# Max over the gate-up product: piece order, PSUM source, late stores, first codes by thirds, and eleven extra matmuls

**Trace summary.** The page is one execution under the profiler, slowest core; times in us unless marked ns, Lnnn a source line. Parts: engine busy times, 40 slices in busy tenths (PEclk is TensorE's granted clock), DMA queues, the critical chain, the costliest instruction groups (busy, mean ns, idle before and its releaser), DMA issues.

```text
span 966.4 us, 13027 instructions
## 1 busy us (share of the span) xinstructions
PE 890.5 (92%) x4712; PEld 478.1 (49%) x4712; DVE 655.9 (68%) x771; ACT 423.2 (44%) x448; POOL 3.0 (0%) x12
## 2 busy tenths in 40 slices
PE   8999999999999999999999999970059999999998
PEld 7999994444444444444444444430024444444443
DVE  2349869655667455288998799559977777775511
ACT  1112325223223232398897862239865545444000
POOL 0000000000000000000000000000000000000000
PEclk9999999999999999999999999995569999999999
DMA  8999972643574433789999545999977899987221
GB/s 330 377 406 323 323 247 99 173 154 123 176 255 131 130 120 122 231 328 421 416 393 374 206 173 213 425 420 358 418 300 265 300 334 347 344 312 287 87 87 65
DMA packets 81587, 255.89 MB, mean 265 GB/s; under 512 B 32082, under 2 KB 32082, under 8 KB 77458
## 3 DMA queue, kind: packets, MB, share of 16 engines
q1 hardware_dynamic: 46066, 198.72, 55.0%
q10 hardware_dynamic: 35488, 56.77, 16.8%
HBM read 175.51 MB, written 73.66 MB: 258 GB/s over the span
## 4 chain that ended last, share of the span: by engine, by line
PE 90%; DMA 6%; ACT 3%; DVE 1%; issue 1%; ACTq 0%; POOL 0%; SPq 0%; DVEq 0%
PE bank L739 17%; PE bank L740 17%; PE bank L741 17%; PE bank L686 12%; PE bank L774 7%; PE bank L776 7%; PE bank L775 7%; DMA up_ring<-up_scratch 3%; PE bank L672 2%; ACT umag L635 2%; PE wt_bank L774 1%; PE bias_bank L774 1%; PE wt_bank L775 1%; PE wt_bank L776 1%; PE bias_bank L775 1%; PE bias_bank L776 1%
## 5 line engine op out<-in xcount | busy, mean ns | idle before, releaser
L550 ACT ACTIVATE stage<-bank 128x512 f32<-128x512 f32 x192 | 112.3, 594 | 224.8 <-PE bank L741 173.6
L774 PE MATMUL bank<-wt_down,o_even 128*128 128x512 f16 x192 | 74.0, 385 | 66.0 <-DVE o_even L1207 66.0
L998 DVE TENSOR_REDUCE tile_max<-stage 128x1 f32<-128x1536 f32 (+1 forms) x62 | 108.4, 1748 | 34.8 <-ACT stage L550 31.7
L739 PE MATMUL bank<-xq_head,wt_up 128*128 x336 | 127.4, 379 | 1.0 <-ACT stage L550 1.0
L739 PE MATMUL bank<-xq_head,wt_gate 128*128 (+1 forms) x336 | 127.4, 379 | 0.3 <-DVE xq_head L985 0.3
L740 PE MATMUL bank<-xq_head,wt_up 128*128 x336 | 127.3, 379 | 0.0
L741 PE MATMUL bank<-xq_head,wt_up 128*128 x336 | 127.3, 379 | 0.0
L740 PE MATMUL bank<-xq_head,wt_gate 128*128 (+1 forms) x336 | 127.3, 379 | 0.0
L741 PE MATMUL bank<-xq_head,wt_gate 128*128 (+1 forms) x336 | 127.3, 379 | 0.0
L686 PE MATMUL bank<-xt,w_ring 128*128 128x128 f32 x1024 | 121.8, 278 | 0.1
L686 PEld LDWEIGHTS bank<-xt,w_ring 128*128 128x128 f32 x1024 | 119.4, 195 | 0.4 <-issue 0.4
(11 more groups left out here) (164 smaller groups left out, 1285.2 us busy)
## 6 DMA issues: line engine op xcount, KB each, us to landing
up_ring<-up_scratch SPq DMA_DIRECT2D x60, 768.0 KB, 7.1
w_ring<-in_L_cond_W_dram SPq DMA_DIRECT2D x32, 1024.0 KB, 6.6
gate_scratch<-stage ACTq DMA_DIRECT2D x32, 768.0 KB, 3.4
gate_ring<-gate_scratch SPq DMA_DIRECT2D x32, 768.0 KB, 9.1
up_scratch<-stage ACTq DMA_DIRECT2D x32, 768.0 KB, 7.7
product_scratch<-prod_ring SPq DMA_DIRECT2D x19, 768.0 KB, 7.9
back_ring<-product_scratch SPq DMA_DIRECT2D x19, 768.0 KB, 12.7
gate_even<-gate_scratch SPq DMA_DIRECT2D x16, 768.0 KB, 7.7
```

The costliest lines, as they stand in the source:

```text
L550: nc.scalar.activation(stage[:, q % 2, n % PIECE_TILES, :], psum[n % BANKS][:, :], ACT.Copy)\
L739: nc.tensor.matmul(bank[:, :], w_hi, x_hi, start=(k == 0), stop=False)
L774: nc.tensor.matmul(bank, o_hi, wt_down[:, 0, k, :], start=(k == 0), stop=False)
L998: V.tensor_reduce(tile_max[:, side, bass.ds(Q * i + q, 1)], stage[:, q % 2, :, :].rearrange("p t c -> p (t c)"), AX.X, ALU.max, apply_abso ...
```

**Timings so far.**

| what | us |
|---|---|
| three timed runs, median | 966.4 |
| the profiled execution, its own time / its span | 968.2 / 966.4 |
| busy: PE, DVE, ACT | 890.5, 655.9, 423.2 |
| last matmul of the up product starts | 644.78 |
| maximum of the last tile (line 1005) starts, of its staged copy | 645.83 |
| up step: reduction starts, GpSimd's result is used (lines 1078, 1082) | 646.87, 647.54 |
| product step: the same two | 706.50, 708.64 |
| signs times codes of piece 0 (line 1190), in between, after 1.07 of waiting for ScalarE | 707.76 to 708.72 |
| up load commands of the ring issued (line 410, 30 of them) | 626.65 to 693.45 |
| VectorE busy from 712 to 966 (254 us), PE busy in the same stretch | 154.17, 250.75 |

**Task.**

```python
def act_qdq(x):                       # 16-bit codes; the step needs the maximum over the whole tensor
    qmax = 2.0 ** 15 - 1.0
    scale = max(max(abs(x)) / qmax, 1e-12)
    return clip(round(x / scale), -qmax - 1.0, qmax) * scale

x0 = x                                # 32 x 128 x 512, f32
x = einsum('bsd,bdh->bsh', x, cond_W[ids]) + cond_b[ids][:, None, :]
x = act_qdq(x)
up = act_qdq(x @ lpbq_dequant(w_up).T)        # 512 -> 1536
gate = act_qdq(x @ lpbq_dequant(w_gate).T)    # 512 -> 1536
sig = fixed_qdq_u16(sigmoid(gate))
gate = act_qdq(gate * sig)
o = act_qdq(gate * up)
return x0 + o @ lpbq_dequant(w_down).T        # 1536 -> 512
```

**Change tried.** Pieces are taken in the order 2 to 27 (loaded), 28 and 29 (read from the six PSUM banks), 30 and 31 (staging), 0 and 1 (loaded). The last six tiles of the up product go to two other PSUM banks in turn, so that the first six stay. The maximum of the last tile is read from PSUM, and its copy comes after it. The load ring has a seventh slot. The stores of pieces 30 and 31 are issued on the sync queue behind the ring's loads. The first gate pieces are loaded earlier. The steps are made with one operation fewer between GpSimd's result and the factor, and two scalar products are made earlier. Signs and codes of piece 0 are made in a head of 512 and a tail of 1024 columns, the head ahead of the last two magnitudes; VectorE multiplies them by thirds. Eleven matmuls whose result is overwritten run on PE once 31 of the 32 maxima are made. In the first chunk the sign product of the next piece comes after a piece's split.

```diff
@@ -36,6 +36,11 @@
 MSLOTS = 4
 ACT_MAG = 3
 TURNED = 7
+LOCAL = 4
+LOADED = PIECES - LOCAL
+UP_SLOTS = (5, 0, 1, 2, 3, 4, 6, 5, 0, 1, 2, 3, 4, 6, 5, 0, 1, 2, 3, 4, 6, 5, 0, 1, 2, 6, 3, 4)
+EVEN_AT, ODD_AT = 21, 22
+WARM = 11
 
 ACT_QMAX = 32767.0
 W_QMAX = 7.0
@@ -103,6 +108,7 @@
         xq_last = place("xq_last", R + 48 * K, [1, KH, 2, CHUNK], f16)
 
         up_ring = place("up_ring", R, [AHEAD, PIECE], f32)
+        up_extra = place("up_extra", R + 48 * K, [1, PIECE], f32)
         umag = place("umag", 96 * K, [MSLOTS, PIECE], i16)
         junk = place("junk", 108 * K, [2, PIECE], bf16)
 
@@ -161,17 +167,34 @@
 
             return (k + RING) % AHEAD
 
-        def up_slot(p):
-
-            return (p + AHEAD - 1) % AHEAD
+        def up_place(p):
+
+            slot = UP_SLOTS[p]
+            return up_ring[:, slot, :] if slot < AHEAD else up_extra[:, slot - AHEAD, :]
+
+        def up_before(p):
+
+            return max((i for i in range(p) if UP_SLOTS[i] == UP_SLOTS[p]), default=None)
+
+        def up_count(p):
+
+            return 16 * UP_SLOTS[:p + 1].count(UP_SLOTS[p])
 
         def max_piece(k):
 
-            return (k - 2) % PIECES if k < 2 else k if k < PIECES - 2 else k - PIECES + 2
+            return (k + 2) % PIECES
+
+        def load_of(k):
+
+            return k if k < LOADED - 2 else k - LOCAL
+
+        def max_of(p):
+
+            return p if p < LOADED - 2 else p + LOCAL
 
         def up_again(q):
 
-            return up_ring[:, up_slot(PIECES - 4 + q % 2), :]
+            return up_place(LOADED - 2 + q % 2)
 
         def gate_again(q):
 
@@ -208,6 +231,12 @@
         psum = [ctx.enter_context(nc.psum_tensor(f"bank{n}", [P, CHUNK], f32)) for n in range(6)]
         wt_bank = ctx.enter_context(nc.psum_tensor("wt_bank", [P, 2, KH, P], f16))
         bias_bank = ctx.enter_context(nc.psum_tensor("bias_bank", [P, 512], f32))
+
+        def up_bank(i, n):
+
+            if isinstance(i, int) and i == 2 * CHUNKS - 1 and n >= BANKS:
+                return bias_bank[:, :] if n % 2 else wt_bank[:, :, :, :].rearrange("p h k n -> p (h k n)").bitcast(f32)
+            return psum[n % BANKS][:, :]
 
         def down_bank(h, r):
 
...
@@ -400,15 +432,16 @@
                 sp.dma_start(back_ring[:, back_slot(k), :], piece_rows(prod_dram, k)).then_inc(back_in[back_slot(k)], 16)
 
 
-            for p in range(PIECES - 2):
-                n = max_piece(p + 2)
+            def load_up(p):
+                n, before = max_piece(max_of(p)), up_before(p)
                 if p < AHEAD:
                     sp.wait_ge(act_made, PIECES - AHEAD + p + 1)
+                elif before is not None:
+                    sp.wait_ge(umag_made, max_of(before) + 1)
                 else:
-                    sp.wait_ge(umag_made, 2 + p - AHEAD + 1)
+                    sp.wait_ge(tile_done, 2 * NT * CHUNKS)
                 sp.wait_ge(stage_out[n % Q % 2], stored(n, 1))
-                sp.dma_start(up_ring[:, up_slot(p), :], piece_rows(up_dram, n)).then_inc(up_in[up_slot(p)], 16)
-
+                sp.dma_start(up_place(p), piece_rows(up_dram, n)).then_inc(up_in[UP_SLOTS[p]], 16)
 
             def load_gate_again(n, q):
                 sp.dma_start(gate_again(q), piece_rows(gate_dram, n)).then_inc(gate_again_in[q % 2], 16)
@@ -421,14 +454,23 @@
                 sp.dma_start(x_res[:, r % 2, :], x_flat[bass.ds(b, 1), :, :].rearrange("a s d -> (a s) d"))\
                     .then_inc(xres_in[r % 2], 16)
 
-            for n in range(2):
-                sp.wait_ge(umag_made, PIECES - AHEAD + n + 1)
-                load_gate_again(n, n)
-            for n in range(2):
-                sp.wait_ge(stage_out[n], 16 * PIECES)
+            for p in range(LOADED - 2):
+                load_up(p)
+            for q, at in ((0, EVEN_AT), (1, ODD_AT)):
+                sp.wait_ge(umag_made, max_of(at) + 1)
+                load_gate_again(q, q)
+                load_up(LOADED - 2 + q)
+            sp.wait_ge(tile_copied, 2 * NT * CHUNKS)
+            for q in range(2):
+                sp.dma_start(piece_rows(up_dram, PIECES - 2 + q), stage[:, q, :, :].rearrange("p t c -> p (t c)"))\
+                    .then_inc(stage_out[q], 16)
+            for q in range(2):
+                sp.wait_ge(stage_out[q], 16 * PIECES)
+            sp.wait_ge(umag_made, PIECES - 2)
             for q in range(2):
                 load_x(q, q)
             for n in range(Q + 1):
+                sp.wait_ge(umag_made, PIECES - 1 if n == 0 else PIECES)
                 sp.wait_ge(ucode_made, n + 1)
                 sp.wait_ge(sgn_made, n + 1)
                 load_again(n + 2, n)
@@ -547,9 +589,11 @@
                     act.wait_ge(stage_out[q % 2], done)
                     act.wait_ge(piece_maxed, Q * i + q - 1)
                 act.wait_ge(tile_done, t + 1)
-                nc.scalar.activation(stage[:, q % 2, n % PIECE_TILES, :], psum[n % BANKS][:, :], ACT.Copy)\
+                if t == 2 * NT * CHUNKS - 1:
+                    act.wait_ge(piece_maxed, 2 * PIECES)
+                nc.scalar.activation(stage[:, q % 2, n % PIECE_TILES, :], up_bank(i, n), ACT.Copy)\
                     .then_inc(tile_copied, 1)
-                if n % PIECE_TILES == PIECE_TILES - 1:
+                if n % PIECE_TILES == PIECE_TILES - 1 and t < 2 * NT * CHUNKS - 2 * PIECE_TILES:
                     act.wait_ge(tile_copied, t + 1)
                     act.dma_start(piece_rows(dram, Q * i + q - side * PIECES),
                                   stage[:, q % 2, :, :].rearrange("p t c -> p (t c)")).then_inc(stage_out[q % 2], 16)
@@ -625,22 +669,33 @@
 
 
             def up_magnitude(k):
-                if k < 2:
-                    src = stage[:, k, :, :].rearrange("p t c -> p (t c)")
-                else:
-                    act.wait_ge(up_in[up_slot(k - 2)], 16 * ((k - 2) // AHEAD) + 16)
-                    src = up_ring[:, up_slot(k - 2), :]
                 if k >= MSLOTS:
                     act.wait_ge(max_used, k - MSLOTS + 1)
+                if LOADED - 2 <= k < LOADED:
+                    for t in range(PIECE_TILES):
+                        ins = nc.scalar.activation(umag[:, k % MSLOTS, t * CHUNK:(t + 1) * CHUNK],
+                                                   psum[PIECE_TILES * (k - LOADED + 2) + t][:, :], ACT.Abs, scale=k_u)
+                    ins.then_inc(umag_made, 1)
+                    return
+                if LOADED <= k < LOADED + 2:
+                    if k == LOADED:
+                        act.wait_ge(tile_copied, 2 * NT * CHUNKS)
+                    src = stage[:, k - LOADED, :, :].rearrange("p t c -> p (t c)")
+                else:
+                    p = load_of(k)
+                    act.wait_ge(up_in[UP_SLOTS[p]], up_count(p))
+                    src = up_place(p)
                 nc.scalar.activation(umag[:, k % MSLOTS, :], src, ACT.Abs, scale=k_u).then_inc(umag_made, 1)
 
-            act.wait_ge(scale_ready, R_UP)
-            for k in range(PIECES):
-                up_magnitude(k)
-
+
+            HEAD, TAIL = slice(0, CHUNK), slice(CHUNK, PIECE)
+
+            def first_up_codes(cols, signs, codes):
+                nc.scalar.activation(sgn[:, 0, cols], gate_again(0)[:, cols], ACT.Sign).then_inc(signs, 1)
+                nc.scalar.activation(ocode[:, 0, cols], up_again(0)[:, cols], ACT.Copy, scale=k_u).then_inc(codes, 1)
 
             def up_codes(i, first):
-                for q in range(Q):
+                for q in range(1 if first else 0, Q):
                     act.wait_ge(gate_again_in[q % 2], 32 * i + (16 if q < 2 else 32))
                     if not first or q >= 2:
                         act.wait_ge(signed_made, Q * i + q - 1)
@@ -652,6 +707,16 @@
                     nc.scalar.activation(ocode[:, q % 2, :], up_again(q), ACT.Copy, scale=k_u)\
                         .then_inc(ucode_made, 1)
 
+            act.wait_ge(scale_ready, R_UP)
+            for k in range(PIECES - 2):
+                up_magnitude(k)
+            act.wait_ge(umag_made, PIECES - 2)
+            act.wait_ge(gate_again_in[0], 16)
+            act.wait_ge(up_in[UP_SLOTS[LOADED - 2]], up_count(LOADED - 2))
+            first_up_codes(HEAD, head_signs, head_codes)
+            for k in range(PIECES - 2, PIECES):
+                up_magnitude(k)
+            first_up_codes(TAIL, sgn_made, ucode_made)
             act.wait_ge(umag_made, PIECES)
             up_codes(0, True)
             with act.Fori(1, CHUNKS) as i:
@@ -728,17 +793,20 @@
             def tile_matmul(i, c, n, wt, first):
 
                 t = NT * i + n
-                if not first or n >= BANKS:
+                bank = up_bank(i, n)
+                if isinstance(i, int) and i == 2 * CHUNKS - 1 and n >= BANKS:
+                    if n >= BANKS + 2:
+                        pe.wait_ge(tile_copied, t - 1)
+                elif not first or n >= BANKS:
                     pe.wait_ge(tile_copied, t - BANKS + 1)
-                bank = psum[n % BANKS]
```

(58 more changed lines are left out.)

**Estimate beforehand.** TensorE was taken to bound the kernel before and after one hole without matmuls; savings of 1.05 (start), 2.2 (loop), 1.9 (step) and 2.0 (clock) sum to 7.15, so 959.2 us, range 957.2 to 962.2.

**Outcome.** Faster: a run takes 0.72% less time than it did.

The changed kernel takes 959.85 us (median of four runs, 959.56 to 961.0) against 966.79 us before: ratio 0.9928, 95% interval 0.9916 to 0.9941. Measured again in another session it took 960.92 against 967.06 us: 0.9933 (0.9916 to 0.9950).

A forecast was written before the change was run, and what follows sets the result against it.

The forecast's parts named there:

- the hole: TensorE's 66.04 us without matmuls before the first down matmul at 711.20; every microsecond taken from it should reach the end.
- Start of the maxima: Before the first product maximum: maximum read from PSUM takes the copy out, about 0.45 of scalar operations go; 1.05 us saved.
- The loop over 32 pieces: First to last product maximum: 31 steps at VectorE's 1.68 us instead of waiting for loads, 54.31 to 52.08; 2.2 us saved.
- The step to the first code: Last maximum's start to first code, 5.06 us: sign product cut to a third, three small operations gone or moved; 1.9 saved.
- The clock: First piece's 36 down matmuls all at full clock: about 2.8 us, counted as 2.0.
- a late piece 1: After TensorE's first down piece: piece 1's codes may be slightly late, one reason the clock's 2.8 us was counted as 2.0.
- The way to slower: Loads starve all 32 steps (1.88 us each), extra matmuls come early, late reloads stall second quarter: about 969 us; slower 0.03.

**Why the prediction was right, and where it was not.**

The kernel was predicted to take 959.2 us, and it took 959.85 (959.56 to 961.0). The main cause is that the time in which TensorE has no down matmuls to do, between the up product and the down product, became shorter: from the start of the last up matmul to that of the first down matmul 66.42 us before (644.78 to 711.20) and 61.66 after (643.23 to 704.89). Of these 4.76 us 1.08 lie before the first product maximum, 1.78 in the loop over the 32 maxima, 1.80 from there to the first code, and 0.10 behind it. After the hole TensorE is busy nearly without a break in both kernels (250.75 of the last 254 us before), so what the hole loses reaches the end. The 4.76 us and 2.39 us of a faster first piece on TensorE make 7.15 us; 1.51 us of them were given back in the first traced execution, which reached the end 5.65 us sooner after the last up matmul than the kernel before. In the second the hole and the first piece gave 6.75 us, 0.1 were given back, and 6.67 reached the end.

That the time came so near to the forecast is in part luck. The loop gave 0.4 to 0.8 us less than counted and the clock 0.4 more, which cancel. And the stage that the change does not touch differs by up to 2.3 us between the eight profiles: of the 7.2 us between the first two spans 1.55 were there before the last up matmul.

- **Start of the maxima: right.** Reading the last tile's maximum from PSUM and dropping scalar operations was to save 1.05 us; the stretch from the last up matmul to the first product maximum went from 5.36 to 4.28 us.
- **The loop over 32 pieces: mechanism right, size too large.** I said that VectorE, at 1.68 us per piece, would set the pace instead of the loads, and counted 2.2 us (54.31 to 52.08). VectorE did: in the changed kernel 30 of the 31 steps take 1.67 to 1.69 us. The whole became 52.53 us, and 52.93 in a second profile, so 1.4 to 1.8 us were saved. The term was mis-sized because I left ScalarE out: before the last two magnitudes it now makes the head of the first signs and codes (0.63 and 0.70 us), and two pieces read from PSUM take it 3.56 us, 1.78 each against VectorE's 1.68. VectorE waits for it 0.38 us, 0.54 in the second profile.
- **What makes the loop faster is more than one part together.** I named the order, the seventh slot and the late stores without saying how they share the gain. With the stores put back ahead of the loads the loop took 55.51 us, 2.5 to 3 us more than with them behind (52.48 to 53.02 in four profiles) and 1.2 more than in the old kernel. With the late stores alone added to the old kernel it took 54.12, as slow as before, and the whole 974.69 us (ratio 1.0077). The old order let the ring stand full while the DMA engines idled (share 0.61 in 652 to 656 us of the span, 0.98 in the changed kernel); freeing them of two stores there brings nothing. With the new order, a seventh slot and two loads fewer the engines are busy there, and then the stores' 3 us count. How these three share the gain is not shown: no run took them apart. By the Trainium skill (DMA: Bandwidth & Descriptors, "Issuing engines are not separate DMA queues") transfers started by ScalarE and by SyncE run on the same 16 engines; the 3 us by which ScalarE's two stores delayed SyncE's loads agree.
- **The step to the first code: right.** 1.9 us were counted, and 5.06 became 3.26. GpSimd's result had waited for the whole sign product of piece 0, used 2.14 us after the reduction started (706.50 to 708.64); in the changed kernel it is used after 0.76 us (701.84 to 702.60). No experiment took this part alone; it is read from the two traces.
- **The clock: mechanism right, counted 2.0.** Piece 0 took 8.13 us instead of 10.52. Before, the first matmuls after 66 us without work started every 0.43 us, at the granted clock of 0.50 (1.2 GHz), and from 716.97 every 0.215 us at 1.00 (2.4 GHz). The Trainium skill (TensorE: Matmul & The Clock Gate, "Wait — 56ns, not 53.3ns?") states 426.7 and 215.7 ns from start to start for 512 columns at these two clocks; the trace agrees. With the extra matmuls taken out of the changed kernel piece 0 took 10.39 us again, so they are worth 2.26 us there; of the whole time this can hardly be told (ratio to the old kernel 0.9942, 0.9926 to 0.9959, with them 0.9928 and 0.9933). The same matmuls added to the old kernel brought 0.07% (ratio 0.9993, 0.9984 to 1.0003): TensorE then waited 2.12 us for piece 1. What makes the difference is an item of the change that I gave no price: in the first chunk the sign product of the next piece now comes after a piece's split. In the old order, there, VectorE first waits 1.89 us for ScalarE's codes of piece 2 and multiplies them for 0.96 us, and only then makes piece 1. In the changed kernel piece 1 comes first, and TensorE's wait for it is 0.18 us. This is read from the traces; no run moved the sign product alone.
- **What was given back: I expected none beyond a late piece 1.** In one traced execution of the changed kernel TensorE waited 1.51 us at chunk 2 for VectorE to empty a PSUM bank of chunk 0. I first took this for the rule. The second trace of the same kernel has 0.2 us of it. What differs is one reload, the gates of piece 4, for which ScalarE waited 4.33 us in the first and 2.83 in the second; VectorE and ScalarE then keep the same pace of 5.98 us per piece up to chunk 2. So there is no margin at this place: VectorE's output comes 0.2 us too late even in the faster execution, and what a slow reload adds reaches the end. With that one token tile finished a piece earlier the reload was slow as well (4.30 us of waiting), and TensorE did not wait: piece 1 to the end took 244.52 us against 246.18 with the slow reload and 244.76 with the fast one. So that order is worth 1.5 us or 0.2, by the execution. The slow reload stands in two of the five profiles of the changed kernel and its variants; why it comes is open.
- **The way to slower,** a load stream that starves every step together with late reloads, did not come. Its price was miscounted: 31 steps of 1.88 us are 58.3 us, 4.0 more than before and not about 5. The nearest to it is the old kernel with only the two stores moved, 974.69 us. The sync queue waited for them, the first reload was issued 3.4 us later than before, and since the old order multiplies the signs into piece 2 ahead of making the codes of piece 1, TensorE waited 4.6 us for piece 1.

**What to carry to other kernels.**

Where a ring of buffers feeds a loop, look at the DMA share at its start as well as at the waits at its end: engines idle behind a full ring are the loads that come late afterwards, and taking other traffic away helped here only once the ring freed its slots early. A store whose landing the queue waits for must go where that landing is long past when the queue needs to go on. Extra matmuls that raise the clock are worth something only if the next operands are ready that much earlier; count the wait behind them first. Where one engine works on several pieces in turn, put what belongs to a later piece behind what the next consumer waits for, or its load sets the time of both.

**What the runs showed of the hardware.**

Two stores of 768 KB issued from the sync queue behind its loads took about 13 us to land (issued at 697.21 and 698.1 in the old kernel with only these two stores moved there, the queue going on at 710.20), against a median of 7.7 us for the up stores that ScalarE issued in the kernel before. The other traffic differed too, so this is no measure of the queues. After 59 us without a matmul the eleven extra ones started every 0.43 us (clock 0.52); then TensorE stood 1.86 us in the old kernel with them, and its next matmuls still had the full clock (1.00 in 708.9 to 716). The same reload of 768 KB, the gates of piece 4, kept ScalarE waiting 4.33 us in one execution of the changed kernel and 2.83 us in another. The stage up to the last up matmul, which the change does not touch until its end, differed by 2.3 us (642.65 to 644.91) between eight profiles, a third of the measured gain; only a comparison from an event just ahead of the change tells its parts apart.
